# A scan-and-settle stage, a collecting stage, an output product and two norms made one program by groups of five tiles

**Trace summary.** How to read it: one execution, slowest core, us unless ns; L and a number is a source line. 1 busy time by engine, 2 the same in 40 slices (tenths; PEclk the granted TensorE clock), 3 DMA queues, 4 the chain that set the end, 5 groups by cost and what they waited for, 6 DMA issues and landing times. The chain is left out here.

```text
span 3186.8 us, 25796 instructions
## 1 busy us (share of the span) xinstructions
PE 1576.2 (49%) x6453; PEld 1086.7 (34%) x6453; DVE 1790.8 (56%) x3968; ACT 1021.1 (32%) x3006; POOL 1830.3 (57%) x1848
## 2 busy tenths in 40 slices
PE   5773466316494584833333333332019299960082
PEld 4332344215263243512222222222015187750062
DVE  6666677665542424626999999999632710000825
ACT  3443233301121111005776677667101122220031
POOL 3777557763763463777777777777240047777020
PEclk8776567555555697555555555555555589985596
DMA  7765446623553241107888888888310011111011
GB/s 243 249 205 183 134 149 217 197 73 115 163 168 118 65 151 56 61 2 221 273 278 279 275 274 277 281 275 274 127 24 0 15 40 10 9 10 9 0 53 40
DMA packets 188973, 445.52 MB, mean 140 GB/s; under 512 B 47511, under 2 KB 105153, under 8 KB 181743
## 3 DMA queue, kind: packets, MB, share of 16 engines
q0 software_dynamic: 96800, 241.68, 26.5%
q1 hardware_dynamic: 82461, 193.54, 16.6%
q10 hardware_dynamic: 9586, 8.93, 0.9%
HBM read 289.25 MB, written 164.89 MB: 143 GB/s over the span
## 5 line engine op out<-in xcount | busy, mean ns | idle before, releaser
L356 POOL DMA_INDIRECT f_rows<-s_table,graph_src x416 | 427.8, 1028 | 215.3 <-issue 106.1
L1791 POOL DMA_INDIRECT ae_kv<-s_keys_values,graph_src x416 | 400.7, 963 | 131.0 <-issue 111.6
L1848 ACT ACTIVATE ae_kv<-ae_kv,ae_arg 128x64 f32<-128x64 f32 x1664 | 402.6, 333 | 1.7
L1360 POOL DMA_INDIRECT s_sorted<-sort_z_record,sort_z_place_i x260 | 272.2, 1047 | 131.5 <-issue 77.4
L2220 POOL DMA_INDIRECT a_ring<-s_gat,a_ring_i x281 | 266.9, 950 | 98.2 <-issue 84.0
L1806 PE MATMUL ae_p_t<-ae_types_bf,ae_pick 52*64 52x512 bf16 x104 | 65.5, 630 | 515.7 <-ACT ae_hotT L1833 453.1
L697 DVE SCALAR_TENSOR_TENSOR f_sums<-f_sums,graph_keep,f_rows 128x256 f32<-128x256 f32 x416 | 201.9, 485 | 170.2 <-ACT f_rows L545 159.0
L1796 POOL DMA_INDIRECT ae_pair<-s_queries,graph_pair_row x208 | 199.4, 959 | 63.4 <-issue 63.4
L1820 PE MATMUL ae_p_r<-ae_rel,ae_hotT 64*128 64x64 f32 x832 | 190.7, 421 | 76.3 <-ACT ae_hotT L1835 76.3
L545 ACT ACTIVATE f_rows<-f_rows,edge_w 128x256 f32<-128x256 f32 x416 | 175.2, 496 | 134.5 <-DMA f_rows<-s_table,graph_src 134.5
L1820 PEld LDWEIGHTS ae_p_r<-ae_rel,ae_hotT 64*128 64x128 f32 x832 | 181.2, 327 | 102.1 <-ACT ae_hotT L1835 101.7
(11 more groups left out here) (608 smaller groups left out, 3534.1 us busy)
## 6 DMA issues: line engine op xcount, KB each, us to landing
s_sums<-f_sums SPq DMA_DIRECT2D x104, 512.0 KB, 3.0
s_sums<-ae_sums SPq DMA_DIRECT2D x52, 1024.0 KB, 5.6
sort_z_row<-in_edge_row SPq DMA_DIRECT2D x20, 832.0 KB, 4.8
s_queries<-in_x SPq DMA_DIRECT2D x3, 3200.0 KB, 13.2
s_slots<-e_rows SPq DMA_DIRECT2D x14, 512.0 KB, 13.4
e_rows<-s_slots SPq DMA_DIRECT2D x14, 512.0 KB, 4.0
s_outs<-e_made_y ACTq DMA_DIRECT2D x14, 512.0 KB
f_rows<-s_table,graph_src POOLq DMA_INDIRECT x416, 3.1
```

The costliest lines, as they stand in the source:

```text
L356: pool.indirect_dma_start(out=rows[:, n % WR, j, :], out_offset=None, in_=io["table"], in_offset=bass.IndirectOffsetOnAxis(ap=S.src[:, t:t ...
L1360: pool.indirect_dma_start(out=io["sorted"], out_offset=bass.IndirectOffsetOnAxis(ap=self.place_i[:, n, j:j + 1], axis=0), in_=self.record[ ...
L1791: pool.indirect_dma_start(out=kv[:, n % AR, j, :], out_offset=None, in_=io["keys_values"], in_offset=bass.IndirectOffsetOnAxis(ap=S.src[:, ...
L1848: ins = a.activation(part, part, ACT.Copy, scale=arg[:, n % 2, h, j + 1:j + 2])
```

**Old kernel.**

| what | value |
|---|---|
| time, median of 3 | 3182.31 us (3182.11 to 3183.93) |
| profiled execution | 3188.52 us, span 3186.8 us |
| busy over the span | PE 1576.2, DVE 1790.8, ACT 1021.1, POOL 1830.3 us |
| 2240 to 2302 us | DVE 42.05, PE 1.70, POOL 14.26 us busy |
| 2302 to 2340 us | DVE 1.91, PE 3.83, POOL 27.08 us busy |
| 2340 to 2390 us | DVE 24.80, PE 11.40, POOL 17.00 us busy |
| 2390 to 2480 us | PE 87.35, DVE 22.60 us busy; granted clock 0.50 |
| 2480 to 2520 us | DVE 36.67 us busy, PE none |
| 2520 to 2560 us | PE 22.06, DVE 20.13 us busy; granted clock 0.59 |
| 2560 to 2930 us | PE 282.21, POOL 259.27 us busy; granted clock 0.87 |

**Task.**

```python
# graph attention (4 heads of 64), edges sorted by dst
scores = jnp.einsum('ehd,ehd->eh', Q[dst], K[src] + 0.2 * rel[:, None, :]) / D ** 0.5
ex = jnp.exp(scores - segment_max(scores, dst)[dst])
w = ex / segment_sum(ex, dst)[dst]
agg = segment_sum(w[:, :, None] * V[src], dst)
msgs = jnp.where(deg > 0, agg, V)
g = layernorm(msgs.reshape(N, H * D) @ Wo + bo + xn) * gamma + beta
x = x + g + mix(xn)
# expert layer: every expert on layernorm(x); a second edge attention sets the gates
h = layernorm(x) @ W_gat                     # 16 columns
e = leaky_relu((h * att_src).sum(-1)[src] + (h * att_dst).sum(-1)[dst])
```

**Patch.** The walk also stores the denominators, as four more columns of each row of sums (`sums1`, 260 columns). The long scans are dropped. The walk's own running maxima are right within a partition, so only the nodes that are split over partitions need mending: from one value a partition (last maximum, first node's maximum, two gates) short scans over 128 entries in four partitions give the scales; one row a partition is fetched from `sums1`, scaled, given the carries by one product, and written back. Behind that write 25 gathers fetch each tile's rows, and one block does, for groups of five tiles, division, transposes, output product, addition, norm, gamma, addition to x, the second norm, its transposes and the 16-column table product. `bo` and `beta` are added earlier, in `mix1`. The table is stored in this block, and `attend1` begins after it; its split of the expert bias on VectorE moves behind its edge flags. Buffers: the queries' ring lies in `xnT`, the first layer's ring of rows in `agg`, and the store of `xn` moves from `project1` to `mix1`.

The diff, cut; the removed functions stand in the kernel above and are not shown again.

```diff
-        S.xnT = Scope(nc, stack, "n2").sb("xnT", [128, KC, NP])
...
-        agg = S.agg
         ends = c.sb("ends", [P, D + NH])
-        with ExitStack() as s2:
-            c2 = Scope(nc, s2, "t1")
-            top = c2.sb("top", [P, NH, T])
-            den = c2.sb("den", [P, NH, T])
-            attend_edges(nc, io, S, top, den, ends)
-            xn = c2.sb("xn_back", [P, NT, D])
-            settle_edges(nc, io, S, top, den, ends, agg, xn)
-            den = c2.sb("dens", [P, NT, 2 * NH])
-            collect1(nc, io, S, agg, den, ends)
-            finish1(nc, io, S, agg, den[:, :, NH:2 * NH], xn)
-
-
-def project1(nc, io, S, agg, xn, sort):
+        tops = c.sb("tops", [P, NAG, NH * (AG + 1)])
+        once = Once(c)
+        attend_edges(nc, io, S, tops, ends, once)
+        finish1(nc, io, S, tops.rearrange("p n (h t) -> p n h t", h=NH), ends, once)
+
+
+class Once:
+    def find(self, v, link, S):
+
+        opens, leads, single = [S.joins[:, i:i + 1] for i in range(3)]
+        link(v.tensor_tensor_scan(self.first_gate[:, :], S.keep[:, :], S.ones[:, 0:1].to_broadcast([P, T]), 1.0,
+                                  ALU.mult, ALU.mult))
+        link(v.tensor_reduce(self.length[:, :], self.first_gate[:, :], AX.X, ALU.add))
+        link(v.tensor_scalar(self.first_gate[:, :], self.first_gate[:, :], 1.0, BIG, ALU.subtract, ALU.mult))
...
+        link(v.tensor_scalar(self.first_node[:, :], self.first_node[:, :], 2.0, None, ALU.subtract))
+        link(v.tensor_scalar(self.base[:, :], S.row[:, :], float(T), float(-E - 1), ALU.mult, ALU.add))
+        link(v.tensor_tensor(self.length[:, :], self.length[:, :], self.base[:, :], ALU.add))
+        link(v.tensor_tensor(self.length[:, :], self.length[:, :], self.valid[:, :], ALU.mult))
+        link(v.tensor_scalar(self.length[:, :], self.length[:, :], float(E), None, ALU.add))
...
+                v.memset(agg[:, :, D:D + NH], 1.0)
...
+                v.wait_ge(rows_in, 32)
+                v.tensor_tensor(bout[:, :], bout[:, :], beta, ALU.add).then_inc(lifted, 1)
+                for t in range(NT):
+                    v.tensor_tensor(xn[:, t, :], xn[:, t, :], bo, ALU.add).then_inc(lifted, 1)
...
-        pair = c.sb("pair", [P, AR, HP, 2 * D])
-        sums = c.sb("sums", [P, 2, AG, D])
+        pair = S.xnT.rearrange("p k n -> p (k n)")[:, 0:AR * HP * 2 * D].rearrange("p (r i d) -> p r i d", r=AR, i=HP)
+        sums = c.sb("sums", [P, 2, AG, D + NH])
...
+                once.find(v, link, S)
...
+                    v.tensor_copy(sums[:, g, :, D:D + NH], dens[:, g, :, 1:AG + 1].rearrange("p h t -> p t h"))
...
-def settle_edges(nc, io, S, top, den, ends, agg, xn):
...
-def collect1(nc, io, S, agg, den, ends):
...
-def finish1(nc, io, S, agg, den, xn):
...
+def finish1(nc, io, S, tops, ends, once):
...
+            @block.sync
...
+                for i in range(G):
+                    sp.dma_start(res[:, i * U:(i + 1) * U, :], rows[:, i * U:(i + 1) * U, :]).then_inc(res_in[i], 16)
+                for i in range(G):
+                    sp.wait_ge(res_in[i], 16)
+                sp.wait_ge(gat_made, 1)
+                sp.dma_start(io["gat"].rearrange("(t p) c -> p t c", p=P), h[:, :, :]).then_inc(gat_sent, 16)
+                sp.wait_ge(gat_sent, 16)
...
             def _(pool):
+                pool.wait_ge(sided, 1)
+                pool.indirect_dma_start(
+                    out=row[:, :], out_offset=None, in_=io["sums1"],
+                    in_offset=bass.IndirectOffsetOnAxis(ap=once.first_end[:, 0:1], axis=0),
+                    bounds_check=E - 1, oob_is_err=False).then_inc(row_in, 16)
+                pool.wait_ge(corrected, 1)
+                pool.indirect_dma_start(
+                    out=io["sums1"], out_offset=bass.IndirectOffsetOnAxis(ap=once.first_end[:, 0:1], axis=0),
+                    in_=row[:, :], in_offset=None, bounds_check=E - 1, oob_is_err=False).then_inc(row_out, 16)
+                pool.wait_ge(row_out, 16)
                 for t in range(NT):
                     pool.indirect_dma_start(
+                        out=agg[:, t, :], out_offset=None, in_=io["sums1"],
                         in_offset=bass.IndirectOffsetOnAxis(ap=S.last[:, t:t + 1], axis=0),
+                        bounds_check=E - 1, oob_is_err=False).then_inc(fetched[t // U], 16)
+
+            @block.tensor
+            def _(pe):
+                pe.wait_ge(sided, 1)
+                pe.transpose(p_x[0][:, 0:P], node_row[:, 0:1].to_broadcast([P, P]), S.ident[:, :]).then_inc(nodes_turned, 1)
+                pe.wait_ge(sided, 2)
+                for i in range(4):
+                    mm = pe.transpose(p_x[1][0:NH, i * P:(i + 1) * P], sides[:, i, :], S.ident[:, :])
+                mm.then_inc(sides_turned, 1)
+                pe.wait_ge(raised, 1)
+                for i in range(2):
+                    mm = pe.transpose(p_t[0][:, i * NH:(i + 1) * NH], gaps[:, i, :], S.ident[0:NH, 0:NH])
+                mm.then_inc(scales_turned, 1)
+                pe.wait_ge(ends_scaled, 1)
+                pe.matmul(p_t[1][:, 0:D + NH], node_hot[:, :], ends[:, :], start=True, stop=True).then_inc(carried, 1)
+                pe.wait_ge(loaded, 5 * 16)
+
+                def turn(t):
+                    pe.wait_ge(scaled, t + 1)
+                    if t >= 2:
+                        pe.wait_ge(copied, t - 1)
+                    for k in range(KC):
+                        mm = pe.transpose(p_t[t % 2][:, k * P:(k + 1) * P], agg[:, t, k * 128:(k + 1) * 128], S.ident[:, :])
+                    mm.then_inc(turned, 1)
+
+                def project(t):
+                    pe.wait_ge(copied, t + 1)
+                    if t >= 3:
+                        pe.wait_ge(added, t - 2)
+                    for k in range(KC):
+                        mm = pe.matmul(product(t), aT[:, t % 3, k, :], w[:, k, :], start=(k == 0), stop=(k == KC - 1))
+                    mm.then_inc(mult, 1)
+
+                def turn_normed(t):
+                    pe.wait_ge(normed, t + 1)
+                    if t >= 2:
+                        pe.wait_ge(copied3, t - 1)
+                    for k in range(KC):
+                        mm = pe.transpose(p_x[t % 2][:, k * P:(k + 1) * P], tile[:, t % U, k * 128:(k + 1) * 128],
+                                          S.ident[:, :])
+                    mm.then_inc(turned3, 1)
+
+                def gate(t):
+                    pe.wait_ge(copied3, t + 1)
+                    for k in range(KC):
+                        mm = pe.matmul(p_h[:, t * CHG:(t + 1) * CHG], xnT[:, k, t * P:(t + 1) * P], wg[:, k, :],
+                                       start=(k == 0), stop=(k == KC - 1))
+                    mm.then_inc(tabled, 1)
+
+                pe.wait_ge(corrected, 1)
+                for s in range(-1, G + 1):
+                    if s + 1 < G:
+                        for t in range((s + 1) * U, (s + 2) * U):
+                            turn(t)
+                            if t > (s + 1) * U:
+                                project(t - 1)
+                        project((s + 2) * U - 1)
+                    if s >= 1:
+                        for t in range((s - 1) * U, s * U):
+                            turn_normed(t)
+                            if t > (s - 1) * U:
+                                gate(t - 1)
+                        gate(s * U - 1)
 
             @block.scalar
             def _(a):
+                a.wait_ge(differed, 1)
+                a.activation(gaps[:, :, :], gaps[:, :, :], ACT.Exp, scale=float(HD) ** -0.5).then_inc(raised, 1)
+
+                def scale(t):
+                    a.wait_ge(reciprocal, t // U + 1)
+                    for hd in range(NH):
+                        part = agg[:, t, hd * HD:(hd + 1) * HD]
+                        ins = a.activation(part, part, ACT.Copy, scale=rec[:, t, hd:hd + 1])
+                    ins.then_inc(scaled, 1)
+
+                def copy(t):
+                    a.wait_ge(turned, t + 1)
+                    if t >= 3:
+                        a.wait_ge(mult, t - 2)
+                    a.activation(aT[:, t % 3, :, :], p_t[t % 2][:, 0:KC * P].rearrange("q (k p) -> q k p", k=KC),
+                                 ACT.Copy).then_inc(copied, 1)
+
+                def copy_normed(t):
+                    a.wait_ge(turned3, t + 1)
+                    a.activation(xnT[:, :, t * P:(t + 1) * P], p_x[t % 2][:, 0:KC * P].rearrange("q (k p) -> q k p", k=KC),
+                                 ACT.Copy).then_inc(copied3, 1)
+
+                for s in range(-1, G + 1):
+                    g = slice(s * U, (s + 1) * U)
+                    if s + 1 < G:
+                        first = (s + 1) * U
+                        scale(first)
+                        scale(first + 1)
+                        copy(first)
+                    if 0 <= s < G:
+                        a.wait_ge(varied, s + 1)
+                        a.activation(std[:, g], var[:, g], ACT.Sqrt).then_inc(rooted, 1)
```

(184 more changed lines are left out.)

252 lines of the change are left out of this document (66 added, 186 removed).

**Estimate beforehand.** A chain of waiting stages, TensorE the longest worker: head, five 22 us groups, fill and drain end at 2416, plus 14 makes 2430 for 2576, 146 us saved; 3182.3 - 146 + 4 = 3040 us, range 3015 to 3070.

**Effect.** The kernel now needs 5.2% less time.

The changed kernel takes 3014.97 us (median of four runs, 3010.14 to 3016.93) where the kernel before takes 3183.12 us beside it: a ratio of 0.9477, 95% interval 0.9455 to 0.9499. That is 168 us less, where 142 were forecast (3040 us, 3015 to 3070). The time lies on the lower edge of that range. The profiled execution took 3013.41 us, its span is 3011.7 us.

A forecast was written before the change was run, and what follows sets the result against it.

The forecast's parts named there:

- Where the gain lies: Between the walk's last sum and the next gathers' first copy, 323 us: 146 us saved there, later gathers only shift.
- the longest single worker: In the 323 us between the walk's last sum and the next gathers' first copy, TensorE was claimed to work longest.
- The serial head: Ahead of the groups: row mended at about 2274, write landed at 2278, first five tiles fetched at 2288 us.
- 22 us a group: Pipeline of five groups behind the first gathers: TensorE 20 us, VectorE 17 us, tied by three product banks, taken as 22.
- TensorE's stop at a group's fourth tile: In each group, three product banks make TensorE wait until VectorE comes to that group; hence 22 us a group.
- the draining: End of the five-group pipeline: 9 us to drain, after 9 us to fill, ending at about 2416 us.
- The clock: In the output products: the bias product was listed as removed; no change of TensorE's clock was named or sized.
- The walk: One more VectorE copy a group, some 0.2 us, filled by GpSimd's issue; 4 us charged.
- The other side: In-order engine programs lock at each group border, a group takes over 50 us: 3195 us; slower given 0.02.

**Why the prediction was right in direction and 25 us short.**

**The main cause.** The kernel became 168 us faster by the medians (175 us between the two traces) because work and waits left the stretch between the walk's last sums and the first copy for the next stage's gathers. Kernels that take the change one step at a time show how that stretch shortens. Replacing the long scans, the settling, the second 25 gathers and the carries by the mending of one row a partition, alone, takes 74 us off (3108.0 us in all). Taking the one-row bias product out of the output product, on top of that, takes 57 us off (3046.9 us). Joining output product, both norms and the table product into one block, but without groups, takes 14 us off (3033.8 us). Running that block in five groups takes 30 us off (3015.0 us; 19 us by the medians).

These shares hold for this order of the steps. With the bias product put back into the finished kernel the time rose by only 19 us (3033.8 us, a stretch of 160.5 us). Taken in that order, joining and grouping the block is worth 82 us (a stretch of 242.9 to 160.5 us) and the bias product 19 us. So the steps are not independent: where the engines work side by side, the bias product costs 19 us and not 57. The 74 us of the first step were measured in one order only.

**Where the gain lies: right.** The forecast put all of it between the walk's end and the next stage's gathers, with everything behind merely shifted. The first copy for those gathers moved by 175.0 us and the span's end by 175.1 us. One reading on the way was off: TensorE was called the longest single worker there, but VectorE was busy for 143.6 us of those 323 us and TensorE for 142.6.

**The serial head: right, a little dear.** This is the mending, the write and the first gathers, which wait for each other. The row was to be mended at 2274, written at 2278 and five tiles there at 2288 us. Its last addition ended at 2270.3, the gathers began at 2276.6, and the first five tiles were there at 2284.8 us.

**22 us a group: too long.** The forecast took VectorE at 17 us a group and TensorE at 3.9 us a tile, 20 us a group, the latter at rates read where the clock stood mostly at its lower level. It then let TensorE's stop at a group's fourth tile, where the three product banks are full, stretch the group to 22 us. Groups came 17.35 us apart. The stop was there: TensorE waited 13.7 us in all for VectorE to empty a bank, and VectorE then waited for the products of the fourth and fifth tile, 1.6 us in the second group and 2.8 to 2.9 us in each later one. Too dear were both the stop, taken as 5 us on top of VectorE's 17, and the engines' own times. VectorE's six passes took 11.2 us in the third group and not 13, so that with the small operations it needed about 15 us beside its waits. TensorE had rates of either clock level (0.65 to 0.80 on average in four of the groups), 87.3 us for the four kinds of its work over 25 tiles where 3.9 us a tile make 97.5. VectorE's work sets most of a group's length: with 5.0 us more of it in each group, they lay 22.5 us apart. TensorE's share enters through the banks, as the 19 us for the bias product put back show. A kernel with more banks was not run. This term alone, with the draining, was forecast at 119 us from the first additions to the last table product and measured 96.3 us; that is 23 of the 29 us by which the next gathers came earlier than forecast (2401 for 2430).

**The clock: missed.** The sum counted the bias product among the things removed without asking what else went with it. In the kernel before, TensorE stood at the lower level for the 89 us of the output products, busy for 87.35 of them. With only that product taken out of the old block, the clock rose to the upper level within three tiles and the stretch became 57 us shorter, about twice the product's own 30.5 us. The forecast came near all the same because it worked forward from the new groups, and their length depends more on VectorE than on TensorE. That the missed clock cost it so little was partly luck.

**The walk: charged 4 us, cost 0.9 us.** From its first group's score product to its last group's it took 774.7 us before and 775.6 us after, though VectorE has one more copy in each group. That GpSimd's issue fills the copy, the forecast's reason, fits this but was not tested.

**The other side** (groups locking at each border, 3195 us) did not come: no group was longer than the last one with its drain, 26.9 us.

**What stays open.** It is shown that the old block kept the lower clock with the one-row product and left it without. Why is not shown: whether it is the one row of weights or the mixture of three kinds of products was not tried. With that product put back into the finished kernel the granted clock over the groups was 0.60 in place of 0.67, low only in part of them, so the order of work around it matters as well.

**What to carry to other kernels.**

Before costing a block of matmuls, read the granted clock beside its busy time: a TensorE that is busy without a gap at 0.50 may be one small product away from a far shorter block (87 to 30 us here), and a bias that is added by a one-row product in every tile is the first thing to try elsewhere. It is not the only thing that goes with a low clock, though: the table products stayed at 0.50 without any such product. And what moving the bias is worth depends on what else runs beside it: 57 us with separate blocks, 19 us where the engines overlap. When stages are joined into a pipeline, put a small extra load on one engine to see whether it sets a group's length, since rates read in the old stages may hold for the other clock level. Read the answer in the spacing of the groups inside a trace. And a repair that touches one row a partition can be worth more than a second pass over all rows, even if it puts a fetch, a write and a wait ahead of everything: here these took 14.7 us from the row's fetch to the first gather in the kernel with the mending alone, whose stretch was still 74 us shorter (17.2 us in the finished kernel).

**What the hardware showed that was not expected.**

- A loop of transposes, two products of 256 columns and one product with a one-row weight ran at a granted clock of 0.50 for 86 us with TensorE shown busy for 85.95 of them. Without the one-row product the same loop was at 0.99 on average from its third tile on.
- With the new block run as one group of 25 tiles, the table products (16 columns) and transposes at its end stayed at 0.50 for 30 us although TensorE was shown busy for 29.4 of them, and no one-row product was among them. The output products of the same block had run at 1.00; 42 us of idle TensorE lay between the two.
- One kernel's executions varied by about 20 us (3023.78 to 3044.52 us for the block as one group), so differences of 10 us were safer to read inside one trace than from the medians of four executions.
